# First attention of a two-layer decoder: another order of matrix products within a head pair, and other PSUM banks

## The diff under test

Within a pair all four tiles of maxima (of the pair ahead) and all four steps of scores now follow one another, then come the sums of the pair behind, the projections, the transposed maxima, and all four steps of weighing of the pair itself. In the last pair the first two chunks of the output projection stand between the scores. The maxima alternate between banks 6 and 7 and banks 2 and 3 in all pairs; the scores alternate between banks 4 and 5 and banks 0 and 1 (in the last pair banks 0 and 1 and banks 6 and 7); the sums move from bank 3 to bank 6 (in the last pair but one they stay in bank 3). The small projections of the context (`small_heads_kv`) come after the scores of pair 0. The orders of ScalarE and VectorE follow, and the waits are rewritten for the new banks. No product is added or left out.

```diff
--- before.py
+++ after.py
@@ -250,11 +250,14 @@
         def qkv_at(i, j):
             return (5 + j, tok[0]) if i == 0 else (4 + j, LATER)
 
-        def max_banks(p, q):
-            return 2 if p == 0 and q % 2 == 1 else 6
-
-        def score_banks(stage, step):
-            return 4 if stage == "A" and step == 1 else 0
+        def max_banks(q):
+            return 2 if q % 2 == 1 else 6
+
+        def score_banks(stage, p, step):
+
+            if stage == "E":
+                return 0
+            return (0, 6)[step % 2] if p == PAIRS - 1 else (4, 0)[step % 2]
 
         def value_bank(stage, g):
             return g % (2 if stage == "A" else 4)
@@ -265,6 +268,8 @@
             return (7, 3)[g] if p == PAIRS - 1 else 3
 
         def sum_bank(stage, p):
+            if stage == "A":
+                return 3 if p == PAIRS - 2 else 6
             return 6 if p == PAIRS - 1 else 3
 
         def by_chunk(v):
@@ -600,7 +605,7 @@
                     if p >= 1:
                         pe.wait_ge(s["k_lo"], p)
                     if stage == "A" and p >= 2:
-                        pe.wait_ge(s["prob"], TT * (p - 2) + 2)
+                        pe.wait_ge(s["prob"], TT * (p - 2) + 3)
                     w = cols(wk, slice(P * p, P * p + P))
                     if stage == "A":
                         ins = mm3(ps[:, 5, :], w, (xh, xl))
@@ -627,11 +632,19 @@
                     if q == 0:
                         pe.wait_ge(s["k_hi"], p + 1)
                         pe.wait_ge(s["q_hi"], p + 1)
-                    read = TT * p + q - (1 if p == 0 else 0)
+                        if p == 2:
+                            pe.wait_ge(B_["v"], 1)
+                        elif p >= 3:
+                            pe.wait_ge(s["recip"], p - 2)
+                    if q == 1 and p >= 2:
+                        pe.wait_ge(s["z"], p - 1)
+                    if q % 2 == 1 and p >= 1:
+                        pe.wait_ge(s["mrow"], p)
+                    read = TT * p + q - 1
                     if read >= 1:
                         pe.wait_ge(s["negmax"], 2 * read)
                     for hh, r in enumerate(own_half):
-                        ins = mm(ps[:, max_banks(p, q) + hh, :], QH[p % 3][r, tok[q]], KH[p % 3][r, :])
+                        ins = mm(ps[:, max_banks(q) + hh, :], QH[p % 3][r, tok[q]], KH[p % 3][r, :])
                     ins.then_inc(s["max"], 1)
 
                 def max_tile(p, i):
@@ -656,11 +669,9 @@
                     pe.wait_ge(s["negmax"], n_max * (p + 1))
                     if p == 0:
                         pe.wait_ge(ident_in, 16)
-                    if p >= 2:
-                        pe.wait_ge(s["recip" if p - 2 < SPREAD_BY_DMA[stage] else "norm"], p - 1)
-                    elif p == 1 and stage == "A":
-                        pe.wait_ge(B_["v"], 1)
-                    elif p == 0 and stage == "E":
+                    if stage == "E" and p >= 2:
+                        pe.wait_ge(s["norm"], p - 1)
+                    elif stage == "E" and p == 0:
                         pe.wait_ge(s["v_act"], 2 * nk - 2)
                     for q in range(nq):
                         ins = pe.transpose(ps[:, 3, tok[q]], minus_max[:, q], ident[:])
@@ -670,18 +681,19 @@
 
                     b = p % 3
                     if k == 0:
-                        pe.wait_ge(s["k_lo"], p + 1)
-                        pe.wait_ge(s["q_lo"], p + 1)
-                        pe.wait_ge(lift_A, 3)
-                        if p == 0:
-
-                            pe.wait_ge(s["v_act"], 2 * nk)
-                    if k == 1:
                         pe.wait_ge(s["k_lo"], min(p + 2, PAIRS))
                         pe.wait_ge(s["q_lo"], min(p + 2, PAIRS))
-                    elif TT * p + k >= 1:
-                        pe.wait_ge(s["prob"], TT * p + (0, None, 1, 3)[k])
-                    bank = score_banks("A", k)
+                        pe.wait_ge(lift_A, 3)
+                    if k == 1 and p == 0:
+
+                        pe.wait_ge(s["v_act"], 2 * nk)
+                    if k >= 2:
+                        pe.wait_ge(s["prob"], TT * p + k - 1)
+                    elif k == (0 if p == last else 1) and p >= 1:
+                        pe.wait_ge(s["prob"], TT * p)
+                    elif p == last:
+                        pe.wait_ge(s["recip"], last - 1)
+                    bank = score_banks("A", p, k)
                     for n, (x, y) in enumerate(((KH, QH), (KH, QL), (KL, QH))):
                         for hh, r in enumerate(own_half):
                             mm(ps[:, bank + hh, :], x[b][r, key[k]], y[b][r, :], start=n == 0, stop=False)
@@ -734,7 +746,10 @@
                     pe.wait_ge(s["padd"], (TT - 1 if stage == "A" else 3) * (p + 1))
 
                     if stage == "A":
-                        pe.wait_ge(s["mrow"], min(p + 2, PAIRS))
+                        if p == last - 1:
+                            pe.wait_ge(s["mrow"], PAIRS)
+                        else:
+                            pe.wait_ge(s["negmax"], n_max * (p + 2) + 2 * TT - 2)
                     else:
                         pe.wait_ge(s["mrow0"], min(p + 2, PAIRS))
                         pe.wait_ge(s["mrow1"], min(p + 2, PAIRS))
@@ -798,8 +813,6 @@
                         pe.wait_ge(s["k_lo"], PAIRS)
                         pe.wait_ge(s["q_lo"], PAIRS)
                         pe.wait_ge(*((rest_in, 16 * len(rest_loads)) if stage == "A" else (woE_in, 16)))
-                        if stage == "A":
-                            pe.wait_ge(s["prob"], TT * last + 2)
                     pe.wait_ge(s["norm"], c + 1 + (groups[0] if c == last else 0))
 
                     for q in range(2 * groups[0], 2 * groups[-1] + 2):
@@ -859,40 +872,26 @@
                 for p in range(PAIRS):
                     ahead, more = p + 1 < PAIRS, p + 2 < PAIRS
                     if stage == "A":
-                        max_pair(p + 1, 0)
-                        score_rows(p, 0)
+                        for k in range(TT):
+                            max_pair(p + 1, k)
+                            score_rows(p, k)
+                            if not ahead and k >= 1 and k < TT - 1:
+                                if k == 1:
+                                    total(p - 1)
+                                project_chunk(k - 1)
                         if p == 0:
-                            max_pair(1, 1)
-                            score_rows(0, 1)
-                        else:
-                            score_rows(p, 1)
-                            max_pair(p + 1, 1)
-                        if p >= 1:
-                            weigh(p - 1, 2)
-                            weigh(p - 1, 3)
-                        else:
                             small_heads_kv()
-                        max_pair(p + 1, 2)
-                        score_rows(p, 2)
-                        if p >= 1:
-                            total(p - 1)
-                        if p == 0:
                             pe.wait_ge(w_lo, 4)
                             pe.wait_ge(w_lo_pool, 2)
+                        elif ahead:
+                            total(p - 1)
                         if more:
                             project_k(p + 2)
                             project_q(p + 2)
-                        if p == last:
-                            project_chunk(0)
-                            project_chunk(1)
-                        max_pair(p + 1, 3)
-                        score_rows(p, 3)
-                        weigh(p, 0)
-                        weigh(p, 1)
                         if ahead:
                             max_rows(p + 1)
-                        if p == last:
-                            weigh(p, 2)
+                        for k in range(TT - (not ahead)):
+                            weigh(p, k)
                     elif ahead:
                         if p >= 1:
                             weigh(p - 1, 2)
@@ -953,8 +952,9 @@
             def small_heads_kv():
 
                 pe.wait_ge(ctx_in, 16 * len(ctx_loads))
-                mm(ps[:, 3, 0:CTX], plain_w["wkB"][:], cT[:])
-                mm(ps[0:CTX, 3, P:2 * P], cT[:], plain_w["wvB"][:]).then_inc(B_["kv"], 1)
+                pe.wait_ge(att["A"]["negmax"], MAXES["A"] + 2 * TT - 2)
+                mm(ps[:, 6, 0:CTX], plain_w["wkB"][:], cT[:])
+                mm(ps[0:CTX, 6, P:2 * P], cT[:], plain_w["wvB"][:]).then_inc(B_["kv"], 1)
 
             def small_heads():
                 s = B_
@@ -1259,7 +1259,7 @@
                 def prob(p, step):
                     i = n_steps * p + step
                     n, width = rows[steps[step][0]], queries * len(steps[step])
-                    bank = score_banks(stage, step)
+                    bank = score_banks(stage, p, step)
                     act.wait_ge(s["score"], i + 1)
                     if i >= SLOTS:
 
@@ -1309,23 +1309,22 @@
                     max_rows(0)
```

(35 more changed lines are left out.)

## The computation

```python
def _L0_attn_ref(x, w_q, w_k, w_v, w_o):
    D_K, D_MODEL, NUM_HEADS = (64, 128, 16)
    ...
    scale = 1.0 / jnp.sqrt(jnp.asarray(D_K, dtype=jnp.float32))
    q = jnp.einsum('bsd,hdk->bhsk', x, w_q)
    k = jnp.einsum('bsd,hdk->bhsk', x, w_k)
    v = jnp.einsum('bsd,hdk->bhsk', x, w_v)
    scores = jnp.einsum('bhqk,bhmk->bhqm', q, k) * scale
    weights = jax.nn.softmax(scores, axis=-1)
    z = jnp.einsum('bhqm,bhmk->bhqk', weights, v)
    b, h, s, dk = z.shape
    z = jnp.transpose(z, (0, 2, 1, 3)).reshape(b, s, h * dk)
    z = jnp.einsum('bse,ed->bsd', z, w_o)
    return x + z
...
x = _layernorm(x + _L0_attn_ref(x, L0_attn_w_q, L0_attn_w_k, L0_attn_w_v, L0_attn_w_o), axis=-1)
x = _layernorm(x + _L0_xattn_ref(x, ctx_1024, ctx_1024, ...), axis=-1)
x = _layernorm(x + _L0_ffn_ref(x, ...), axis=-1)
x = _layernorm(x + _L1_attn_ref(x, ...), axis=-1)
x = _layernorm(x + _L1_xattn_ref(ctx_1024, x, ...), axis=-1)
x = _layernorm(x + _L1_ffn_ref(x, ...), axis=-1)
```

## Baseline

| quantity | before |
|---|---|
| median of 3 timed runs | 359.63 us (359.37 to 359.89) |
| profiled execution: span of its slowest core (core 6) | 358.5 us |
| the same, quickest core | 355.7 us |
| PE busy | 340.9 us (95%) |
| DVE busy | 245.0 us (68%) |
| ACT busy | 194.5 us (54%) |
| POOL busy | 170.4 us (48%) |
| PE's share of the chain that ended last | 80% |
| 20 to 110 us of the span (the pairs of the first attention): PE busy | 89.3 of 90.0 us |
| the same stretch: DVE, ACT, POOL busy | 60.0, 50.5, 69.3 us |
| granted TensorE clock in each slice of 5 us there | 1.00 |

### Profiler output for the unedited kernel

One profiled execution on the slowest core, in us unless ns is written; L12 is line 12 of the kernel. 1 busy time (PEld: TensorE's weight loads), 2 busy tenths in 40 slices (PEclk: granted clock), 3 DMA queues, 4 the chain that ended last, 5 costly groups with the idle time before them and its releaser, 6 DMA issues.

```text
span 358.5 us, 6517 instructions; the slowest of 8 cores (355.7 to 358.5 us)
## 1 busy us (share of the span) xinstructions
PE 340.9 (95%) x2408; PEld 251.4 (70%) x2408; DVE 245.0 (68%) x518; ACT 194.5 (54%) x373; POOL 170.4 (48%) x143
## 2 busy tenths in 40 slices
PE   7999999999999989998899999998899999999994
PEld 3665546455456878797787888866677777766994
DVE  3866677668721689779579889746777777734555
ACT  3585565464541157265169999566555555533421
POOL 2147577998584746210037322360554666662301
PEclk9999999999999999999989999999999999999998
DMA  7995100110011420000344010012021122200000
GB/s 206 260 275 203 29 18 17 29 32 16 16 29 31 133 102 3 2 0 9 82 88 111 17 49 2 1 41 58 17 51 44 38 48 50 51 1 2 3 0 15
DMA packets 18839, 19.55 MB, mean 55 GB/s; under 512 B 7851, under 2 KB 15480, under 8 KB 18296
## 3 DMA queue, kind: packets, MB, share of 16 engines
q1 hardware_dynamic: 18664, 19.01, 19.8%
q10 hardware_dynamic: 144, 0.13, 0.1%
HBM read 12.64 MB, written 1.18 MB: 39 GB/s over the span
## 4 chain that ended last, share of the span: by engine, by line
PE 80%; DVE 10%; DMA 4%; ACT 2%; issue 2%; SPq 1%; POOL 1%; DVEq 0%; ACTq 0%
PE ps L555 75%; PE ps L666 2%; PE ps L1006 2%; DVE res L1761 2%; DMA arena<-wkA_dram 1%; PE ps L578 1%; DMA arena_r<-k_scratch 1%; DMA k_scratch<-arena 1%; DVE minus_max L1549 1%; DVE arena_r L1526 1%; DVE stats L1462 1%; DVE over_sum L1579 0%; ACT arena L1374 0%; POOL gl L505 0%; DVE x L1476 0%
## 5 line engine op out<-in xcount | busy, mean ns | idle before, releaser
L555 PE MATMUL ps<-arena_r 64*128 64x512 f32 (+4 forms) x608 | 110.7, 373 | 2.6 <-ACT arena L1257 0.9
L555 PEld LDWEIGHTS ps<-arena_r 64*128 64x128 f32 (+2 forms) x608 | 69.1, 184 | 29.4 <-issue 9.8
L1269 ACT ACTIVATE arena<-ps 128x1024 f32<-128x1024 f32 (+1 forms) x56 | 53.2, 963 | 44.3 <-PE ps L555 41.8
L417 POOL TENSOR_TENSOR arena<-arena 128x1024 f32<-128x1024 f32 x23 | 55.0, 2393 | 18.6 <-ACT arena L1269 16.9
L1549 DVE TENSOR_REDUCE minus_max<-ps 128x1 f32<-128x512 f32 x64 | 41.0, 683 | 22.1 <-PE ps L555 22.0
L555 PE MATMUL ps<-wD_h,wqB_h 128*128 128x384 f32 x230 | 54.2, 343 | 0.0
L555 PE MATMUL ps<-arena 128*64 128x512 f32 (+2 forms) x288 | 51.8, 485 | 0.0
L1416 ACT ACTIVATE arena<-ps,negm 128x512 f32<-128x512 f32 x64 | 43.0, 723 | 1.6 <-DVE negm L1830 1.6
L555 PEld LDWEIGHTS ps<-wD_h,wqB_h 128*128 128x128 f32 x230 | 41.7, 192 | 2.9
L1830 DVE TENSOR_REDUCE negm<-ps 128x1 f32<-128x512 f32 x64 | 39.7, 679 | 4.4 <-PE ps L555 4.4
L555 PE MATMUL ps<-keyh,att_w 128*128 128x256 f32 (+2 forms) x128 | 35.5, 343 | 2.0 <-ACT att_w L1351 1.1
(11 more groups left out here) (218 smaller groups left out, 576.5 us busy)
## 6 DMA issues: line engine op xcount, KB each, us to landing
arena_r<-arena_r SPq DMA_DIRECT2D x16, 148.0 KB, 2.4
gate_up<-gate_up_dram SPq DMA_DIRECT2D x1, 2304.0 KB, 11.9
over_all<-over_sum SPq DMA_DIRECT2D x56, 32.0 KB, 1.9
downF<-downF_dram SPq DMA_DIRECT2D x1, 1152.0 KB, 14.6
arena_r<-q_scratch SPq DMA_DIRECT2D x4, 256.0 KB
arena_r<-k_scratch SPq DMA_DIRECT2D x8, 128.0 KB
arena_r<-arena_r SPq DMA_DIRECT2D x16, 64.0 KB, 2.1
arena<-wvA_dram SPq DMA_DIRECT2D x2, 256.0 KB, 5.1
```

The source lines that it names most:

```text
L417: nc.gpsimd.tensor_tensor(acc[p % 2], first, pt[(TT * p + k) % SLOTS], ALU.add).then_inc(s["padd"], 1)
L555: return pe.matmul(out, lhsT, rhs, start=start, stop=stop, skip_group_check=True)
L1269: nc.scalar.activation(pt[i % SLOTS][0:n, 0:2 * width].rearrange("p (hh t) -> p hh t", hh=2), ps[0:n, bank:bank + 2, 0:width], ACT.Exp, sc ...
```

## Forecast, written ahead of the run

The prediction took TensorE, busy nearly all the time between 20 and 110 us, as the bound: 3.5 us from maxima and scores plus 1.0 us from weighing, 4.5 us, less 0.7 us for waits, gave 355.8 us, range 354.7 to 357.6 us.

## On the chip

The kernel now needs 1.2% less time.

The changed kernel took 355.52 us (median of 4 runs, 355.12 to 356.86), the kernel before, beside it on the same chip, 359.76 us: a ratio of 0.9884, 95% interval 0.9855 to 0.9913, so 4.2 us less.

The account below looks back on a forecast made before the run.

Parts of the forecast that it names:

- That a TensorE busy all the time could still finish sooner: Between 20 and 110 us, TensorE at full clock gets faster only if the same products start closer together, which they can.
- The size of a visit: First attention: some 0.25 us for each visit to maxima and scores; two weighing visits cost 0.14 us more than one.
- The waits within the long visit: Maxima and scores: should just fit; TensorE 1.12 us a step, exponential 0.96 us, VectorE's maxima 1.37 us a tile.
- The feared other side: Bank reads pace the long visit at 1.37 us a step: 7.0 us lost, 362.1 us; slower by over 0.2%: chance 0.05.
- The 0.7 us set aside for new waits: Taken off for waits the new order brings, at pair 0 and in the last pair, where GpSimd's additions have less time.
- 4.5 - 0.7 = 3.8 us: Attention stage: 4.5 us saved by fewer visits (3.5 us maxima and scores, 1.0 us weighing), less 0.7 us for new waits.

## Looking back

### Why the prediction was right, and where a term was off

**The main cause.** The first attention makes the same matmuls with fewer changes of kind on TensorE. A kind is the part of TensorE that a matmul uses, as the profile writes it: 64*128 (64 rows, 128 columns) for maxima and scores, 128*64 for the weighing, 128*32 for the sums, 128*128 for projections and transposed maxima. An unbroken run of one kind is a visit. A pair of heads had three visits to maxima and scores and two to weighing, and it has one of each now; with sums, projections and transposes that is four changes of kind in place of eight. The period of a pair went from 11.71 to 11.02 us. The stage, from the first transposed maxima to the first matmuls behind the attention, went from 101.07 to 96.73 us, 4.34 us less, against a measured gain of 4.2 us (355.52 us, ratio 0.9884, interval 0.9855 to 0.9913). Of it 3.42 us come from the five pairs of the middle. That the changes of kind cost this time was shown by putting them back into the changed kernel: with weighing and transposes taken in turns, and no product or bank altered, the stage went to 102.35 us and the kernel to 361.4 us. With 21 small products of another kind put among the scores it took 365.1 us; with products of the same kind in the same places 357.3 us.

**That a TensorE busy all the time could still finish sooner: right.** The forecast read this from the spacing of starts, not from the busy share. The profile records a matmul of 512 columns as 0.39 us long while the next starts 0.23 us after it, so the longer step at a change of kind still shows as busy. A change costs 0.15 us (weighing and transposes in turns) to 0.20 us (the foreign product less the product of the same kind, 0.53 - 0.13 = 0.40 us for two changes).

**The size of a visit: nearly right, with one term left out.** Forecast: 0.25 us for each visit to maxima and scores and 0.14 us for each to weighing, 0.64 us a pair. Measured: 0.41 us for two of the first (0.21 each) and 0.14 us of the second. Left out was the rest of the pair: the transposes moved from behind the weighing to behind the projections, whose matmuls have the same 128*128 shape, and sums, projections and transposes together fell from 2.75 to 2.61 us. The sum came out at 0.69 us a pair. The errors went opposite ways, and that the sum was so close is partly luck.

**The waits within the long visit: right that they fit, with VectorE's pace mis-sized.** The forecast took 1.37 us a tile for VectorE, two reads of 0.68 us, against 1.12 us for TensorE's step, and left the difference to the two banks and the other products. But the recorded reads overlap: eight of them take 4.88 us in the changed kernel (44.24 to 49.12 us), 1.2 us a tile, and TensorE's step takes 4.82 / 4 = 1.2 us too:

```profile
44.24 4.88 DVE L1548 TENSOR_REDUCE minus_max<-ps 128x1 f32<-128x512 f32 x8 [3.11 <-PE ps L560]
```

VectorE hardly falls behind. ScalarE needs 1.0 us a step. In a pair of the middle TensorE's own rows show no wait; its weight loads stand idle for 0.16 and 0.17 us behind an exponential in the long visit, which may be part of why that visit took 4.82 us and not the 2.50 + 2 x 1.12 = 4.74 us of the spacing before. The feared other side, in which VectorE sets the pace and the kernel takes 362.1 us, did not come with two pairs of banks. With the second pair taken away it did: then each step waited some 0.5 us, the visit took 7.80 us in place of 4.82, and the kernel 377.25 us in its one run.

**The 0.7 us set aside for new waits: right in place, too low in size.** At the start of pair 1 TensorE waits 0.66 us for VectorE to finish the small context products of pair 0, which now share bank 6 with the maxima. In the last pair it waits 0.46 us for GpSimd's last addition. Together that is 1.12 us. The 0.34 us wait for ScalarE in pair 0 was there before too.

**A gain in pair 6 that the forecast didn't have.** Pair 6 went from 10.98 to 9.64 us, 0.65 us more than a pair of the middle gained. The kernel before had two waits there, and both are for banks. A normalisation of 2.56 us on VectorE delayed the reading of a maximum, and a visit took 2.99 us (88.94 to 91.93) in place of 2.50 us, of which the profile shows 0.22 us as a wait. With VectorE's reads of the maxima halved in the kernel before, the pair took 10.51 us. And its last ten matmuls took 1.75 us in place of 1.36 us, since the last scores went to the banks that ScalarE's exponential read until 96.28 us. The changed kernel puts successive steps of scores into different banks; no run took that alone. This gain offsets what the new waits took beyond the 0.7 us, which again is luck: 4.5 - 0.7 = 3.8 us was forecast for the stage, and it gave 4.34 us.

**The rival that mostly fell.** The other reading of the same gain is that the new banks removed hidden waits. With VectorE's reads of the maxima halved in the kernel before, a pair of the middle still took 11.72 us and the kernel 359.9 us, against 360.3 us unaltered; and in the trace of the kernel before the matmuls within a visit start every 0.23 to 0.24 us, with all of the excess at its two ends. So but for some 0.9 us in pair 6 the banks don't bring the gain; they permit the order that does. And the order can't be had in pieces: the kernel before with only the weighing drawn together took 370 us, since its transposes then waited 9.4 us for maxima whose reading the divided weighing had covered. In the changed kernel sums and projections stand there.

**What makes a change of kind cost.** At the inserted foreign product the weight loads stood idle for 0.36 us, and its own load began in the same moment as its matmul (48.60 us), while the load of one kind before it started 0.23 us ahead of its matmul. The Trainium skill, page "TensorEngine Tiling (Array Packing)", section "Key Properties", says that changing the tiling mode, not just the tile, drains TensorE. The two kernels with products inserted in the same places agree: 0.53 us for the foreign one, 0.13 us for the one of the same kind. With one pair of banks for the maxima, where a wait emptied TensorE in the middle of one kind, a run of ten cost 0.22 us on top of the wait, which fits the emptying as the larger part. How the 0.15 to 0.20 us divide between the emptying of the array and the weight load that isn't hidden was not separated by a run.

### What to carry to other kernels

Where TensorE is busy all the time, compare the start-to-start time of one group of matmuls at two lengths: the difference per matmul is the work, the remainder is what each visit costs, and multiplied by the number of visits it is what an order by kinds can save. Before drawing visits together, look what each of them covers, and whether the banks allow the longer run: the wait that moves into the open can be nine times what the visit cost (1.3 us against 0.14 us here). When a second pair of banks enables a better order, judge the two together, since either alone can be a loss: the new order with the old banks for the maxima took 377.25 us, and one part of the order in the kernel before 370 us.

### What the runs showed of the hardware that was not expected

- An inserted 128*128 product of 256 columns costs 0.53 us among 64*128 products, against 0.13 us for the same columns in products of their own kind; I had expected 0.36 us.
- The cost isn't the same for every change: 0.20 us between 64*128 and 128*128, 0.15 us between 128*64 and 128*128.
- A small operation of VectorE took 2.40 us beside GpSimd's additions. The timeline of the changed kernel in pair 0, VectorE and GpSimd:

```profile
24.74 7.42 POOL L422 TENSOR_TENSOR arena<-arena 128x1024 f32<-128x1024 f32 x3 [0.90 <-DVE att_w L1648]
...
29.85 2.40 DVE L1655 TENSOR_TENSOR x<-x 128x77 fp32r<-128x77 f32 x1
32.18 0.28 DVE L1656 TENSOR_TENSOR v_b<-ps,bvB 77x128 f32<-77x128 f32 x1
```

The subtraction of 128x77 elements ends at 32.25 us, when GpSimd's additions end (24.74 + 7.42 = 32.16), and the next operation, which reads PSUM, takes 0.28 us. The 0.66 us wait of TensorE for the context products ends behind these two. That GpSimd's additions are what held the subtraction up is not shown: no run was made on it.
